# An opening stage in another order: argument and product ahead of choices and places, fourth mix ahead of shifts and first attention, and the part behind the last mix listed one by one

## What was changed

Nothing is computed otherwise; orders and two places in PSUM differ. On VectorE and ScalarE the first tile's argument, exp and product come one turn earlier. On TensorE the mix of the fourth tile stands ahead of the repeated shifts, and the first attention behind them and behind the turned tiles. In each turn VectorE does argument and product, then place and choice, then the scan and the moments of the mix, and the modulated rows behind these. Groups are chosen and placed one turn later (`CHOOSE, PLACE = 6, 7`). Behind the last mix the loops of VectorE and ScalarE are replaced by a list. GpSimd scatters group 0 in two halves of four ahead of the roots of tiles 6 and 7 and the other 24 behind the last root; before, 11 scatters stood ahead of it. The sums of groups 1 to 3 go to bank 0.

```diff
--- before.py
+++ after.py
@@ -293,9 +293,9 @@
     GROUPS = ((0, 2), (2, 2), (4, 2), (6, 2))
     G = len(GROUPS)
     LAST = [t + n - 1 for t, n in GROUPS]
-    CHOOSE, PLACE = 5, 6
+    CHOOSE, PLACE = 6, 7
     ROUND_TO_P = float(3 * 2 ** 22 * P)
-    AHEAD_OF_ROOTS, BETWEEN_ROOTS = {8: 3, 9: 3, 10: 4}, {8: 1}
+    AHEAD_OF_ROOTS, BETWEEN_ROOTS = {9: 4, 10: 4}, {}
     END = J + 5
     w0 = lay0["w0"]
     AHEAD, BACK = 6, 4
@@ -396,12 +396,14 @@
     def MIXED(j): return bank[0 if j in APART else 2]
     ST = bank[4][:, 2 * P:3 * P]
     def AT(b): return bank[5 if b == 0 else 1][:, 0:D]
+    def PS(g): return bank[5][:, D:D + E] if g == 0 else bank[0][:, 0:E]
+    def CNT(g): return bank[5][:, D + E:D + 2 * E] if g == 0 else bank[0][:, E:2 * E]
     def wide(g): return GROUPS[g][1] * B
     def tokens(g): return slice(GROUPS[g][0], GROUPS[g][0] + GROUPS[g][1])
     def group(t): return max(g for g in range(G) if GROUPS[g][0] <= t)
     def of_group(ps, g): return ps[:, 0:wide(g) * E].rearrange("p (n e) -> p n e", e=E)
     def LG(g): return of_group(bank[7], g)
-    PS, CNT, TAB = bank[5][:, D:D + E], bank[5][:, D + E:D + 2 * E], bank[7][0:2, 384:384 + P]
+    TAB = bank[7][0:2, 384:384 + P]
     def over_tiles(ap, n=GT): return ap.unsqueeze(1).to_broadcast([P, n, E])
     def both_chosen(g): return lay0["chosen"][:, :, GROUPS[g][0] * B:GROUPS[g][0] * B + wide(g), :]
     def chosen(k, g): return lay0["chosen"][:, k, GROUPS[g][0] * B:GROUPS[g][0] * B + wide(g), :]
@@ -683,7 +685,7 @@
             s = g % 2
             limit, offset = m["limit"], m["offset"]
             v.wait_ge(counts.sem, counts.now(g))
-            step(nc.vector.tensor_scalar(m["pages"][:], CNT, (P - 1) / 2, ROUND_TO_P, ALU.add, ALU.add))
+            step(nc.vector.tensor_scalar(m["pages"][:], CNT(g), (P - 1) / 2, ROUND_TO_P, ALU.add, ALU.add))
             nc.vector.tensor_scalar(limit[1 - s][:], m["pages"][:], ROUND_TO_P, None, ALU.subtract)
             nc.vector.scalar_tensor_tensor(m["reach"][:], m["pages"][:], ROUND_TO_P, offset[s][:], ALU.subtract, ALU.add)
             step(nc.vector.scalar_tensor_tensor(m["grown"][:], m["pages"][:], ROUND_TO_P, limit[s][:], ALU.subtract, ALU.subtract))
@@ -700,7 +702,7 @@
             new_pages(g)
             v.wait_ge(position.sem, position.now(g))
             within = m["within"][s][:, 0:n]
-            step(nc.vector.tensor_tensor(within, m["earlier"][s][:, 0:n], over_tiles(PS, n), ALU.add))
+            step(nc.vector.tensor_tensor(within, m["earlier"][s][:, 0:n], over_tiles(PS(g), n), ALU.add))
             v.sem_inc(position_in.sem, 1)
             nc.vector.tensor_tensor(where, within, over_tiles(m["offset"][s][:], n), ALU.add)
             step(nc.vector.tensor_tensor(later, within, over_tiles(m["limit"][s][:], n), ALU.is_ge))
@@ -737,33 +739,57 @@
         input_weights()
         normalized(1)
         moments_of_x(2)
-        for k in range(END + 1):
-            if 0 <= k - 3 < J:
+        for k in range(J + 1):
+            if H2 <= k:
                 key_argument(k - 3)
                 weighted_value(k - 3)
-            if 0 <= k - 4 < J:
-                modulated(k - 4)
             if k == 3:
                 finish_rows(0)
-            if 0 <= k - 3 < J:
+            if k - PLACE in LAST:
+                place(LAST.index(k - PLACE))
+            if k - CHOOSE in LAST:
+                choose(LAST.index(k - CHOOSE))
+            if 0 <= k - 3:
                 scan(k - 3)
-            if 0 <= k - 1 < J:
+            if 0 <= k - 1:
                 moments_of_mixed(k - 1)
             if k == 1:
                 normalized(2)
                 moments_of_x(3)
             if k == 2:
                 normalized(3)
+                key_argument(0)
+                weighted_value(0)
             if k == 3:
                 output_weights()
-            if 0 <= k - 3 < J:
+            if k == H2:
+                add_attention(0)
+                constants()
+                add_attention(1)
+            if k == H2 + 1:
+                modulated(0)
+            if H2 < k < J:
+                modulated(k - 4)
                 add_attention(k - 3)
-            if k == H2:
-                constants()
-            if k - PLACE in LAST:
-                place(LAST.index(k - PLACE))
-            if k - CHOOSE in LAST:
-                choose(LAST.index(k - CHOOSE))
+        add_attention(J - 3)
+        key_argument(J - 2)
+        modulated(J - 4)
+        weighted_value(J - 2)
+        modulated(J - 3)
+        scan(J - 2)
+        choose(1)
+        key_argument(J - 1)
+        add_attention(J - 2)
+        weighted_value(J - 1)
+        place(1)
+        scan(J - 1)
+        modulated(J - 2)
+        add_attention(J - 1)
+        choose(2)
+        modulated(J - 1)
+        place(2)
+        choose(3)
+        place(3)
         make_table()
         finish_rows(1)
         columns(1)
@@ -859,28 +885,47 @@
         nc.scalar.activation(m["gate_th"][:], m["gate_bc"][:], ACT.Tanh, scale=0.5).then_inc(gate_tanh, 1)
         nc.scalar.activation(m["u_exp"][:], m["u_bc"][:], ACT.Exp).then_inc(exps, 1)
         nc.scalar.activation(lay0["decay"][:], m["dec_raw"][:], ACT.Exp).then_inc(exps, 1)
-        for k in range(END + 1):
-            if 0 <= k - 3 < J:
+        for k in range(J + 1):
+            if 1 <= k - 3 < J:
                 key_tanh(k - 3)
                 key_exp(k - 3)
+            if k == H2 + 1:
+                turned_h(0)
             if k == 0:
                 features(0)
+            if k == H2:
+                keep_wide(range(B, 2 * B))
             if 0 <= k - 2 < J:
                 mixed_features(k - 2)
+            if k == 2:
+                key_tanh(0)
+                key_exp(0)
             if k in (1, 2, 3):
                 features(k)
             if k == 3:
                 keep_wide(range(0, B))
-            if 0 <= k - 4 < J:
+            if H2 + 1 < k < J:
                 turned_h(k - 4)
+            if k == H2 + 1:
+                turned_h(1)
             if 0 <= k - 1 < J:
                 mixed_normalized(k - 1)
             if k in (1, 2):
                 copy_rows(0, (k - 1,))
-            if k == 3:
-                keep_wide(range(B, 2 * B))
             if k - CHOOSE in LAST:
                 lead_of(LAST.index(k - CHOOSE))
+        key_tanh(J - 2)
+        key_exp(J - 2)
+        turned_h(J - 4)
+        mixed_features(J - 1)
+        key_tanh(J - 1)
+        turned_h(J - 3)
+        lead_of(1)
+        key_exp(J - 1)
+        turned_h(J - 2)
+        lead_of(2)
+        turned_h(J - 1)
+        lead_of(3)
         copy_rows(1)
 
         def expert_features(i):
@@ -1035,12 +1080,13 @@
             s = g % 2
             if g == 0:
                 pe.wait_ge(ready, 4)
+                pe.wait_ge(attn_used.sem, attn_used.now(LAST[0] + CHOOSE - 3))
             else:
                 pe.wait_ge(position_in.sem, position_in.now(g - 1))
             pe.wait_ge(counted.sem, counted.now(g))
-            nc.tensor.matmul(PS, m["before"][:], m["group_sum"][s][:], start=True, stop=False)
-            nc.tensor.matmul(PS, m["ones"][:], m["base"][s][:], start=False, stop=True).then_inc(position.sem, 1)
-            nc.tensor.matmul(CNT, m["ones"][:], m["base"][1 - s][:], start=True, stop=True).then_inc(counts.sem, 1)
+            nc.tensor.matmul(PS(g), m["before"][:], m["group_sum"][s][:], start=True, stop=False)
+            nc.tensor.matmul(PS(g), m["ones"][:], m["base"][s][:], start=False, stop=True).then_inc(position.sem, 1)
+            nc.tensor.matmul(CNT(g), m["ones"][:], m["base"][1 - s][:], start=True, stop=True).then_inc(counts.sem, 1)
         pe.wait_ge(silu, 1)
         pe.wait_ge(wmod_in[0], 16)
         mod_columns(0)
@@ -1052,29 +1098,36 @@
                 pe.wait_ge(w0_ready, 1)
             if k >= H2 and k - 1 < J:
                 mix(k - 1)
+            if k == H2:
+                repeat_shifts()
             if 0 <= k - 3 < J:
                 turn_wkv(k - 3)
             if k == 3:
                 turn_x(k)
+            if k == H2 + 1:
+                turn_h(0)
             if 0 <= k - 2 < J:
                 turn_mixed(k - 2)
             if 0 <= k - 1 < H2 - 1:
                 mix(k - 1)
             if k == 3:
                 repeat_gates()
-            if k - PLACE in LAST:
-                positions(LAST.index(k - PLACE))
-            if 0 <= k - 5 < J:
+            if k == H2:
+                attention(0)
+            if H2 < k and k - 5 < J:
                 router(k - 5)
-            if 0 <= k - 3 < J and k != 3:
+            if H2 < k and k - 3 < J:
                 attention(k - 3)
-            if 0 <= k - 4 < J:
-                turn_h(k - 4)
             if 0 <= k - 2 < J:
                 key_value(k - 2)
-            if k == 3:
-                repeat_shifts()
-                attention(k - 3)
+            if k == H2:
+                attention(1)
+            if k - CHOOSE in LAST and k > J + 1:
```

(5 more changed lines are left out.)

## The program it belongs to

```python
# layer 0, B=2, T=1024, D=256, 64 states, 16 experts, 2 chosen per token
h = layernorm(x) * (1 + ca) + sa
g = sigmoid(gate)
x_shift = (roll(h, -T // 2) @ W_shift.T) * g + h * (1 - g)      # "mix"
x_norm  = layernorm(x_shift) * ln_gamma + ln_beta
k, v = x_norm @ W_key.T, x_norm @ W_value.T
wkv = exp(-exp(time_first) * sigmoid(k)) * v                    # "argument", exp, "product"
state[t] = state[t - 1] * exp(time_decay) + wkv[t]              # "scan"
x = x + ga * (state @ W_output.T)                               # "attention"
h = layernorm(x) * (1 + cb) + sb                                # "modulated"
top 2 of softmax(h @ router_w)                                  # "choice"
x = x + gb * sum over the two of w_e * (silu(h @ gate_e) * (h @ up_e)) @ down_e
# layer 1: a retention layer with a gated MLP, then a quantized gated MLP (not touched)
```

## Where the time went without the edit

| | before |
|---|---|
| median of three runs | 615.64 us (612.9 to 616.12) |
| profiled execution | 614.86 us, span 612.9 us |
| TensorE busy over the span | 551.0 us, 90% |
| VectorE busy | 381.6 us, 62% |
| ScalarE busy | 261.5 us, 43% |
| GpSimd busy | 288.5 us, 47% |
| last scatter of the opening issued | 136.21 us |
| first matmuls of the expert stage | 141.64 us |
| share of GpSimd's scatters in the chain that ended last | 2% |

### Profiler output for the unedited kernel

How to read it: one execution, slowest core, us unless ns; L and a number is a source line. 1 busy time by engine, 2 the same in 40 slices (tenths; PEclk the granted TensorE clock), 3 DMA queues, 4 the chain that set the end, 5 groups by cost and what they waited for, 6 DMA issues and landing times.

```text
span 612.9 us, 10047 instructions
## 1 busy us (share of the span) xinstructions
PE 551.0 (90%) x3360; PEld 468.7 (76%) x3360; DVE 381.6 (62%) x1058; ACT 261.5 (43%) x609; POOL 288.5 (47%) x353
## 2 busy tenths in 40 slices
PE   2879867547999999999999999989999999999996
PEld 2657756416878878888888888868888888888885
DVE  3647886732453656887887887645566686565532
ACT  1463331104766655455455444534444343333331
POOL 1312263670004768889889574424334334334322
PEclk9998986566999999999999999989999999999998
DMA  8959811224677641311221211011010200010011
GB/s 244 268 149 313 271 44 52 78 99 125 167 212 204 186 142 38 87 56 33 87 50 29 59 44 17 1 35 27 18 26 6 44 0 2 1 35 9 27 36 34
DMA packets 81234, 51.39 MB, mean 84 GB/s; under 512 B 52384, under 2 KB 77216, under 8 KB 81056
## 3 DMA queue, kind: packets, MB, share of 16 engines
q1 hardware_dynamic: 76496, 41.59, 24.9%
q0 software_dynamic: 3072, 8.39, 4.5%
q10 hardware_dynamic: 1616, 0.78, 0.8%
HBM read 32.12 MB, written 18.61 MB: 83 GB/s over the span
## 4 chain that ended last, share of the span: by engine, by line
PE 74%; DVE 11%; issue 5%; ACT 4%; POOL 3%; DMA 1%; ACTq 1%; POOLq 0%; DVEq 0%; SPq 0%
PE bank L109 44%; PE bank L1111 6%; PE bank L2066 5%; PE bank L1124 3%; PE bank L2063 3%; POOL slot_in L499 2%; PE bank L2052 2%; PE bank L1099 2%; PE bank L2019 2%; PE bank L973 1%; PE bank L1539 1%; PE bank L2044 1%; PE bank L1118 1%; PE bank L1105 1%; DVE front_centred L647 1%
## 5 line engine op out<-in xcount | busy, mean ns | idle before, releaser
L1334 POOL TENSOR_TENSOR mlp_h_lo<-mlp_hid,mlp_h_hi 128x512 fp32r<-128x512 f32 (+1 forms) x48 | 63.9, 1331 | 127.0 <-ACT mlp_h_hi L1507 127.0
L1671 POOL DMA_INDIRECT ret_y<-slot_out,slot x32 | 33.0, 1032 | 59.2 <-DMA slot_out<-front_yout 51.4
L1507 ACT CAST mlp_h_hi<-mlp_hid 128x512 fp32r<-128x512 f32 (+1 forms) x48 | 29.8, 620 | 47.7 <-DVE mlp_hid L1408 27.4
L1410 DVE SCALAR_TENSOR_TENSOR mlp_hid<-bank,mlp_s_in,mlp_sil 128x512 f32<-128x512 f32 (+1 forms) x24 | 18.0, 752 | 42.4 <-ACT mlp_sil L1499 42.4
L1111 PE MATMUL bank<-w_exp,front_e_f 128*128 x188 | 41.9, 347 | 0.2
L773 DVE TENSOR_TENSOR front_e_hid<-front_e_silu,bank 128x96 f32<-128x96 f32 x47 | 11.9, 254 | 48.0 <-ACT front_e_silu L896 46.8
L499 POOL DMA_INDIRECT slot_in<-front_h,slot x32 | 31.9, 996 | 13.9 <-issue 8.6
L109 PE MATMUL bank<-w_qkvg_hi,ret_f_hi 128*128 128x512 f32 x96 | 38.2, 398 | 0.0
L1408 DVE TENSOR_TENSOR mlp_hid<-mlp_sil,bank 128x512 f32<-128x512 f32 (+1 forms) x24 | 16.5, 687 | 34.7 <-ACT mlp_sil L1499 34.6
L109 PE MATMUL bank<-w_qkvg_hi,ret_f_lo 128*128 128x512 f32 x96 | 37.5, 391 | 0.0
L109 PE MATMUL bank<-w_qkvg_lo,ret_f_hi 128*128 128x512 f32 x96 | 37.4, 389 | 0.0
(11 more groups left out here) (279 smaller groups left out, 1686.4 us busy)
## 6 DMA issues: line engine op xcount, KB each, us to landing
slot_in<-front_zeros SPq DMA_DIRECT2D x1, 6016.0 KB, 20.4
front_xin<-slot_in SPq DMA_DIRECT2D x47, 128.0 KB, 2.5
slot_out<-front_yout SPq DMA_DIRECT2D x47, 128.0 KB, 2.1
ret_rope<-in_rope SPq DMA_DIRECT2D x8, 512.0 KB
x<-in_x SPq DMA_DIRECT2D x8, 256.0 KB, 8.3
out<-x SPq DMA_DIRECT2D x8, 256.0 KB, 2.3
w_exp<-in_w_gate SPq DMA_DIRECT2D x8, 192.0 KB, 4.2
w_exp<-in_w_up SPq DMA_DIRECT2D x8, 192.0 KB, 4.3
```

Of the source, the lines that this page charges most:

```text
L1334: nc.gpsimd.tensor_tensor(m["h"][1][part, j, :], m["hid"][g % 2][part, :], f32(m["h"][0][part, j, :]), ALU.subtract).then_inc(h_lo.sem, 1)
L1410: nc.vector.scalar_tensor_tensor(hid, up, m["s_in"][part, 1, j:j + 1], sil, ALU.mult, ALU.mult).then_inc(prod.sem, 1)
L1507: nc.scalar.copy(m["h"][0][hidden(j), j, :], m["hid"][g % 2][hidden(j), :]).then_inc(h_hi.sem, 1)
L1671: nc.gpsimd.indirect_dma_start(y_of(t)[:, k, b, :], None, slot_out[0:passed.pages_by(t) * P, :], bass.IndirectOffsetOnAxis(ap=keep["slot"] ...
```

## Timing with the edit

New time over old: 1.0141, so slower.

The changed kernel takes 624.12 us (median of four runs, 623.53 to 625.27) against 615.88 us before, a ratio of 1.0141 with a 95% interval of 1.0098 to 1.0184: 8.2 us slower, where 7 us faster was forecast. The profiled execution has a span of 621.7 us against 612.9, 8.8 us longer. All of it lies in the opening.

What follows compares the result with a forecast made beforehand. GpSimd's scatters behind the last root were taken to end the opening: last moments 10 us earlier, less 3 us for three more scatters, put the last scatter 7 us earlier. Forecast 608.5 us, range 603.5 to 613.

Steps and rivals of the forecast that it cites:

- What ends the opening: Opening: GpSimd issues scatters nearly back to back behind the last root, released by VectorE's last moments; experts wait for the last scatter.
- The cost of three more scatters: GpSimd behind the last root: 24 scatters instead of 21, 3 x 1.29 us less a 0.8 us wait, costs 3 us.
- the places of the groups stay ahead of GpSimd: VectorE needs 7 us for a choice and a place, GpSimd some 10 us a group, so places should stay ahead.
- The last moments come 10 us earlier, near 98: VectorE, end of the opening: three gains together bring the last moments from 108.29 us to near 98.
- The first term: Fourth mix on TensorE, put ahead of repeated shifts and attention, with the first product earlier: ends some 5 us sooner.
- The second term: VectorE, modulated rows behind scan and moments of the mix: three or four turns lose some 0.4 us each, 1.5 in all.
- The third term: VectorE waits 3.29 and 1.33 us for the last two attentions; a choice and modulated rows there fill 3.5 of 4.6 us.
- The way to a slower kernel: VectorE's row of choice, place and sums, or half-clock TensorE, keeps last moments near 108: 618.5 us; chance of slower 0.04.

## Looking back

### Why the prediction was wrong

**The main cause.** The change made TensorE wait inside its own list. It put the turning (transposing) of h of the first tile ahead of the turning of the fourth mix, while VectorE forms that h behind four other steps of its turn: argument, product, scan and the moments of the mix. TensorE stood still for 3.23 us there, and the lead of 3.00 us that the pipeline had at tile 1 was a lag of 2.76 at tile 2 and of 4.98 at tile 3. With nothing changed but those rows of h formed a turn earlier, the kernel took 620.06 us instead of 624.12, and the moments behind the last attention, which release GpSimd's last scatters, came 3.1 us sooner. The second cause, of the same size in time and foreseen in the forecast at 3 us, is that 24 instead of 21 scatters stand behind the last root: with 21 again, and nothing else, it took 620.04 us. With both edits and the root of the fourth mix ahead on GpSimd (the three edits) it took 617.50 us, a ratio of 1.0018 (0.9989 to 1.0047) to the kernel before. The last moments still came 3.3 us late then, in good part because a choice of experts came later on VectorE: with it and the scan ahead, and h of tile 4 early, they came at 108.75 us, against 108.29 before the change, in an execution that ran 0.7 us early from its first tile on.

**What ends the opening: right.** The forecast was that GpSimd's scatters behind the last root end it, and that everything ahead of the last moments on VectorE counts. The last scatter is issued 9.1 us later, the expert stage starts 9.5 us later, the span is 8.8 us longer. The forecast took the start of the expert stage before the change as 141.64 us; that is its second pair of matmuls, the first starts at 140.76, and nothing in the sum hangs on it.

**The cost of three more scatters: right.** It was put at 3 us; from the last moments to the last scatter it is 30.98 us instead of 27.92, 3.06 more. The 4.08 us less in time with 21 scatters at the end are medians of 4 and 10 runs; by the timelines, from the last moments to the last scatter, it is 3.35 us. That the places of the groups stay ahead of GpSimd was right too: it waits for none of them there.

**"The last moments come 10 us earlier, near 98": this is the step that failed.** They came 6.0 us later, at 114.32 instead of 108.29. The sum had three terms, and each took a local gain for one of the whole pipeline.

The first term, 5 us from the fourth mix, was more than met where it was read and lost behind it. The mix ran at 2.4 GHz and ended over 7 us sooner, at 44.4 instead of 51.9 us. But its root on GpSimd waited from 48.06 to 50.93 us behind another root (with only that order turned the kernel took 622.66 us, 1 to 2 us less; on top of the early h it brought nothing to the last moments), its turning waited for h, and the stretch at the half clock, 1.2 GHz, came back from 56 to 66 us instead of 45 to 52. What that stretch alone costs was not measured. With the wait for h removed the clock still fell, to 0.67 and 0.65 of full speed from 55 to 65 us. That the fall would go away was taken for granted from one row of doubled duration.

The second term, 0.4 us a turn from scan and moments ahead of the modulated rows, did not come. From the addition of attention 2 to that of attention 5 the pipeline took 27.3 us instead of 24.9, and 2.2 of these 2.4 us were lost between attention 2 and 3. There TensorE ran at the half clock, and the change had put the turning of h behind key and value in its list. On ScalarE the copy of the turned h stands ahead of the normalized mix and of the key's tanh. Timeline of ScalarE after:

```profile
65.89 0.59 ACT L863 COPY front_hT<-bank 128x512 f32<-128x512 f32 x1 [4.71 <-PE bank L1065]
66.37 1.02 ACT L841 ACTIVATE front_mn<-bank,front_mix_shift,front_mix_rstd 128x256 f32<-128x256 f32 x2
67.28 0.28 ACT L854 ACTIVATE front_kth<-bank 128x128 f32<-128x128 f32 x1
```

Key and value of tile 3 were done at 65.0 us, and their tanh ran at 67.28. VectorE had formed this h by 59.8 us, so it was TensorE's list and clock and not VectorE that made it late. One tile on it was VectorE: h was formed at 72.11 us, behind scan and moments, TensorE waited 0.27 us for it, and the tanh ran at 74.25 although key and value were done at 71.9. This term's account is read from the timeline; no run tests it.

The third term, 3.5 of 4.6 us of waiting in the last turns, was filled on VectorE and opened elsewhere. The waits of 3.29 and 1.33 us for attention 6 and 7 are gone; a wait of 3.93 for the last key's tanh came. From attention 5 to attention 7 it took 22.0 us instead of 21.1. TensorE waited 3.91 us for h of tile 4 and then 1.42 for a choice. The choice had become later, and a router on TensorE may not overwrite the scores before the choice has read them, so attention 6 and the last key and value stood behind that router. With the three edits and h of tile 4 early, this wait was 2.04 us and it took 22.46 us from attention 4 to attention 6; with the choice and the scan ahead as well, 0.59 us and 20.65, as long as before the change (20.63).

**The way to a slower kernel was named with the right sign and a third of the size.** The strongest way to a slower kernel was said to be last moments that stay near 108 us, so that three scatters stand alone: 618.5 us. That TensorE might run at the half clock was named there too, but only as what would keep the last moments in place. The other 6 us, at the last moments, came from waits between the lists of different engines, for which the forecast had no term, with the half clock behind them.

What stays open: with h of tiles 0 and 4 early, the root of the fourth mix first, 21 scatters at the end, and choice and scan ahead, the kernel took 616.41 us against 615.06, a ratio of 1.0009 (0.9984 to 1.0034). Why its mixes, with a lead of over 7 us at the fourth, do not end ahead of the kernel before was not taken apart further than the stretch at the half clock.

### What to carry to other kernels

When one step moves up in the list of one engine, go through the lists of the others for what stands ahead of the steps that should profit: here a turned h on TensorE, and by the timeline a root on GpSimd and a copy on ScalarE, gave back a lead of several us. Follow one mark per tile (here the addition of the attention) from before to after instead of adding up local gains; the sum of three gains was 10 us, the mark moved 6 us the other way. Nor do repairs add up: three that brought 9.6 us one by one brought 6.6 together. A later reader holds the next writer of the same bank, and all that stands behind that writer; and work on a serial tail, such as 1.27 us for each scatter, belongs into the idle time ahead of it.

### What was not expected of the hardware

The half clock did not go away with the wait for h. In the kernel before, TensorE was granted 0.51 of full speed from 45 to 52 us although it had just been busy for 4.53 of 5 us, among others with 12 matmuls that contract over 2 partitions, and had one wait of 0.77 us; in the changed kernel, with the fourth mix between these, it had 1.00 there. It then fell to half at 56.0 us, behind a wait of 1.87 us and inside one of 3.23. In the run with h of the first tile early it fell between 56.5 and 57 us, when TensorE had been at work again since 55.34 behind one wait of 2.28 us. Which of these makes it fall was not tried.
